# Where five pieces of work stand in a fused transformer layer: first tile of the last pass transposed on TensorE, last output projection between quarters of the second MLP product, chunk 1's norms ahead of the Wo load, sums taken later

**Profiler page.** One profiled execution on the slowest core, in us unless ns is written; L12 is line 12 of the kernel. 1 busy time (PEld: TensorE's weight loads), 2 busy tenths in 40 slices (PEclk: granted clock), 3 DMA queues, 4 the chain that ended last, 5 costly groups with the idle time before them and its releaser, 6 DMA issues.

```text
span 3014.5 us, 50598 instructions; the slowest of 8 cores (2996.9 to 3014.5 us)
## 1 busy us (share of the span) xinstructions
PE 2865.3 (95%) x16993; PEld 1609.1 (53%) x17106; DVE 1838.7 (61%) x3112; ACT 1028.4 (34%) x1885; POOL 158.0 (5%) x292
## 2 busy tenths in 40 slices
PE   5799999888999998989999899999999999999999
PEld 2465566555567665766676344444444444444444
DVE  2688788864565665656665555555555655555653
ACT  1565566453323322333233222222222222222221
POOL 0111111110000000000000000000000000000000
PEclk8999999999999999999999999999999999999999
DMA  9887777476656565766667622222222222222122
GB/s 223 157 176 174 169 176 173 120 158 196 231 184 199 190 194 176 215 182 204 200 220 209 178 64 63 52 48 60 64 64 53 53 56 60 64 63 53 46 53 53
DMA packets 504615, 397.31 MB, mean 132 GB/s; under 512 B 353572, under 2 KB 398756, under 8 KB 503080
## 3 DMA queue, kind: packets, MB, share of 16 engines
q1 hardware_dynamic: 494376, 368.90, 44.4%
q0 software_dynamic: 9984, 25.17, 5.7%
HBM read 280.70 MB, written 83.90 MB: 121 GB/s over the span
## 4 chain that ended last, share of the span: by engine, by line
PE 56%; DMA 20%; DVE 11%; issue 6%; SPq 6%; ACT 1%; DVEq 1%; POOL 0%; ACTq 0%; POOLq 0%
PE P L1023 15%; PE P L1002 15%; PE P L1009 15%; DMA prep<-uT 4%; DMA prep<-gT 4%; DMA prep<-dT 4%; PE P L883 3%; SPq L448 2%; DMA x2r<-scr_x 2%; PE P L837 2%; PE P L855 2%; DVE psums L1377 2%; DMA scr_x<-hb 1%; PE P L942 1%; DVE prep L1382 1%
## 5 line engine op out<-in xcount | busy, mean ns | idle before, releaser
L1002 PE MATMUL P<-Gw,xqT 128*128 128x512 fp8e4 x2048 | 485.5, 380 | 12.4 <-DMA xqT<-xq 11.2
L1009 PE MATMUL P<-Uw,xqT 128*128 128x512 fp8e4 x2048 | 484.0, 379 | 0.0
L1746 ACT ACTIVATE sg<-P,gs 128x512 f32<-128x512 f32 x256 | 175.9, 687 | 831.2 <-PE P L1002 756.3
L942 PE MATMUL P<-PJ,hid 128*128 128x512 bf16 x2000 | 447.5, 381 | 2.5
L1023 PE MATMUL P<-Dw,pT 128*128 128x512 fp8e4 x2048 | 447.1, 379 | 0.0
L1718 ACT ACTIVATE hid<-P,fcb_s 128x256 bf16<-128x256 f32 x512 | 214.9, 471 | 456.0 <-PE P L855 444.8
L1534 DVE TENSOR_TENSOR pbuf<-sg,P 128x512 f32<-128x512 f32 x256 | 175.1, 684 | 294.3 <-PE P L1009 291.1
L1002 PEld LDWEIGHTS P<-Gw,xqT 128*128 128x128 bf16 x2048 | 200.6, 98 | 255.6 <-issue 15.4
L1009 PEld LDWEIGHTS P<-Uw,xqT 128*128 128x128 bf16 x2048 | 200.5, 98 | 242.1 <-issue 0.8
L1023 PEld LDWEIGHTS P<-Dw,pT 128*128 128x128 bf16 x2048 | 200.4, 98 | 241.6
L942 PEld LDWEIGHTS P<-PJ,hid 128*128 128x128 bf16 x2048 | 200.0, 98 | 235.8 <-issue 6.1
(11 more groups left out here) (119 smaller groups left out, 3016.7 us busy)
## 6 DMA issues: line engine op xcount, KB each, us to landing
prep<-gT SPq DMA_DIRECT2D x128, 256.0 KB, 3.7
prep<-uT SPq DMA_DIRECT2D x128, 256.0 KB, 3.7
prep<-dT SPq DMA_DIRECT2D x128, 256.0 KB, 3.7
xr<-x SPq DMA_DIRECT2D x32, 512.0 KB, 5.3
scr_x<-hb SPq DMA_DIRECT2D x32, 512.0 KB, 4.0
x2r<-scr_x SPq DMA_DIRECT2D x32, 512.0 KB, 6.7
xp<-x SPq DMA_DIRECT2D x32, 512.0 KB, 7.1
scr_x<-xp SPq DMA_DIRECT2D x32, 512.0 KB, 4.2
```

The lines of the kernel that those rows point to most:

```text
L942: mm = t.matmul(out=bank[:], lhsT=hid[:, (kc + 16) % 32, 128 * j:128 * (j + 1)], rhs=PJ[:, kc, 512 * n:512 * (n + 1)], start=(kc == first) ...
L1002: mm = t.matmul(out=GB[n % 2][:], lhsT=xqT[i % 2][:, kc, :], rhs=Gw[:, kc, 512 * n:512 * (n + 1)], start=(kc == 0), stop=(kc == KC - 1))
L1009: mm = t.matmul(out=UB[n % 2][:], lhsT=xqT[i % 2][:, kc, :], rhs=Uw[:, kc, 512 * n:512 * (n + 1)], start=(kc == 0), stop=(kc == KC - 1))
L1746: a.activation(out=sg[k % 2][:], in_=(P[0], P[1])[n % 2][:], func=AF.Silu, scale=gs[i % 2][:]).then_inc(f_sg, 1)
```

**Old kernel.**

| what | value |
|---|---|
| time, median of 3 runs | 3023.57 us (3018.39 to 3077.82) |
| profiled execution, its own time | 3016.03 us |
| span in the trace, slowest core | 3014.5 us |
| TensorE busy | 2865.3 us, 95% of the span |
| VectorE busy | 1838.7 us, 61% |
| ScalarE busy | 1028.4 us, 34% |
| GpSimd busy | 158.0 us, 5% |
| busy share of the DMA engines, 57 to 115 us | 0.97 |
| the same, 1630 to 1680 us | 0.95 |
| the same, 1680 to 3014 us | 0.25 |

**Computes.**

```python
h = _layernorm(x) * (1 + ca) + sa                    # per sequence, from silu(c) @ wmod
# _L0_attn_ref(h):
xn = layer_norm(h, ln1_w, ln1_b)
q, k, v = xn @ q_w.T + q_b, xn @ k_w.T + k_b, xn @ v_w.T + v_b     # 16 heads of 64
q, k = elu(q) + 1, elu(k) + 1
kv = einsum('bhnd,bhne->bnde', k, v)                 # per token, over the heads
attn = einsum('bhnd,bnde->bhne', q, kv) / einsum('bhnd,bnd->bhn', q, k.sum(axis=1))[..., None]
y = h + attn @ o_w.T + o_b
y = y + gelu(layer_norm(y) @ fc_w.T + fc_b) @ proj_w.T + proj_b
x = x + ga * y
h = _layernorm(x) * (1 + cb) + sb
# ternary weights (scale: mean of |w|), activations rounded to 8 bits by row
gate, up = silu(bitlinear(h, w_gate)), bitlinear(h, w_up)
x = x + gb * bitlinear(gate * up, w_down)
```

**Patch.** It does five things. First, GpSimd issues the load of `Wo` after chunk 1's reciprocal roots instead of before them, and VectorE computes chunk 1's norms in one go, ahead of chunk 0's products (`ln_chunk(1)`); TensorE begins a chunk's first product when half of its transposed input is there. Second, in the first MLP chunk the last attention chunk's products move from slots 0, 3, 6, 9, 12 to slots 5, 7, 9, 11, 13. Third, the last output projection moves from ahead of the second MLP product to behind its first quarter, which runs in banks P4 to P7. Fourth, the sum over the partitions of the weights' absolute values moves from slot 4 to slot 9 of its chunk on TensorE, and behind that chunk's first 16 background steps and its norm bias on VectorE. Fifth, TensorE transposes the first tile of the last pass inside the last product of the GELU MLP, ScalarE copies it out, and the load of the up weights (`Uw`) is issued half a first product earlier, all of it ahead of the gate weights.

```diff
-    OAFTER = (3, 6, 9, 11)
+    OAFTER = (4, 6, 8, 10)
...
+    P0B = [P[4], P[5], P[6], P[7]]
+    p0free = [(at_mask, 8 * NX), (at_mask, 8 * NX), (at_num, 4 * NX), (at_rec, 4 * NX)]
...
-    pfirst = [(at_mask, 8 * NX), (at_mask, 8 * NX), (at_num, 4 * NX)] + [xuse[u] for u in xlast]
+    pfirst = [(pj_t, u + 1) for u in range(3)] + [xuse[u] for u in xlast]
...
+                    s.wait_ge(fc_mm, 32 * (NP - 1) + 16)
+                    for i in range(4):
+                        s.dma_start(out=Uw[:, :, 1024 * i:1024 * (i + 1)],
...
                     s.wait_ge(fc_mm, 32 * NP)
...
-                        if c == NP - 1 and j == 0:
-                            tr_q(0)
...
                     if c < 0:
                         g.wait_ge(wk_in, 16)
                         w_load(Wq, "qT", wq_in)
+                    if c == 0:
                         g.wait_ge(wq_in, 16)
                         w_load(Wo, "oT", wo_in)
...
-                t.wait_ge(ev_out, 8 * c + 8)
+                t.wait_ge(ev_out, 8 * c + 4)
...
+                                if sl == 0 and b == 0 and kc == 4:
+                                    t.wait_ge(ev_out, 8 * c + 8)
...
-                if u == 0:
-                    attn_S(a0)
-                elif u in (3, 6, 9):
-                    attn_ND(a0 + u // 3 - 1)
-                    attn_S(a0 + u // 3)
-                elif u == 12:
-                    attn_ND(a0 + 3)
+                if u in (7, 9, 11, 13):
+                    attn_ND(a0 + (u - 7) // 2)
+                if u in (5, 7, 9, 11):
+                    attn_S(a0 + (u - 5) // 2)
                 fc_use(0, u, xbank("f", 0, u))
                 if u in OAFTER:
                     o_use(NX - 2, OAFTER.index(u))
-            for n in range(4):
-                o_use(NX - 1, n)
...
             t.wait_ge(gelu_out, 32)
-            banks = [pbank("p", 0, u) for u in range(4)]
             for k, r in enumerate(PJPART):
                 t.wait_ge(pj_in[r], 16)
+                if k == 1:
+                    for n in range(4):
+                        o_use(NX - 1, n)
...
-                    if c == CS + 1 and u == 4:
+                    if c == CS + 1 and u == 9:
                         t.wait_ge(sum_step, 1)
...
+                        if c == NP - 1 and u == 3:
+                            pj_mms(c, u, bank, FCORD[:24], FCORD[0], FCORD[31])
+                            t.wait_ge(f_xq, 1)
+                            for kc in range(KC):
+                                tr = t.transpose(out=TR[:, 128 * kc:128 * (kc + 1)],
+                                                 in_=xq[:, 128 * kc:128 * (kc + 1)],
+                                                 identity=ident[:])
+                            tr.then_inc(ptr_mm, 1)
+                            mm = pj_mms(c, u, bank, FCORD[24:], FCORD[0], FCORD[31])
...
-            UB = [P[2], P[4]]
-            t.wait_ge(pj_t, 4 * NP)
+            UB = [P[4], P[2]]
             for i in range(NT + 1):
-                if i < NT:
-                    t.wait_ge(f_xqT[i % 2], 16 * (i // 2 + 1))
+                if i == 0:
+                    t.wait_ge(pev_out, 8 * NP + 1)
+                elif i < NT:
+                    t.wait_ge(f_xqT[i % 2], 16 * ((i + 1) // 2))
...
+            def ln_chunk(c):
+                i0, i1 = 2 * c, 2 * c + 1
+                for step in (ln_stats, ln_aggr, ln_center, ln_scale, ln_stats2, ln_aggr2,
+                             ln_nbias):
+                    step(i0)
+                    step(i1)
...
-            for i in range(2, 4):
-                ln_stats(i)
+            ln_chunk(1)
...
+            a.wait_ge(ptr_mm, 2 * NP + 1)
+            a.activation(out=xqT[0][:, :, :].rearrange("p k t -> p (k t)"), in_=TR[:],
+                         func=AF.Identity).then_inc(pev_out, 1)
```

More of the change, by code:

```diff
@@ L289, in build_nc @@
     pidx = {}
[L290 to L294, removed]
+    P0B = [P[4], P[5], P[6], P[7]]
+    p0free = [(at_mask, 8 * NX), (at_mask, 8 * NX), (at_num, 4 * NX), (at_rec, 4 * NX)]
+    for c in range(1, NP):
+        for u in range(16):
+            pidx[("f", c, u)] = len(puse)
+            puse.append((gelu_out, 32 * c + 2 * u + 2))
         for u in range(4):
@@ L601, in _ @@
                     x1_load(1)
+                    s.wait_ge(fc_mm, 32 * (NP - 1) + 16)
+                    for i in range(4):
+                        s.dma_start(out=Uw[:, :, 1024 * i:1024 * (i + 1)],
+                                    in_=scr_w8[1][:, 1024 * i:1024 * (i + 1)].rearrange(
+                                        "(k p) m -> p k m", p=128)).then_inc(u_in[i], 16)
                     s.wait_ge(fc_mm, 32 * NP)
@@ L606, in _ @@
                                         "(k p) m -> p k m", p=128)).then_inc(g_in[i], 16)
-                        s.dma_start(out=Uw[:, :, 1024 * i:1024 * (i + 1)],
-                                    in_=scr_w8[1][:, 1024 * i:1024 * (i + 1)].rearrange(
-                                        "(k p) m -> p k m", p=128)).then_inc(u_in[i], 16)
                 for pi in range(2, 6):
@@ L948, in _ @@
             t.wait_ge(gelu_out, 32)
-            banks = [pbank("p", 0, u) for u in range(4)]
             for k, r in enumerate(PJPART):
                 t.wait_ge(pj_in[r], 16)
+                if k == 1:
+                    for n in range(4):
+                        o_use(NX - 1, n)
                 for u in range(4):
-                    mm = pj_mms(0, u, banks[u], range(8 * r, 8 * r + 8), 0, 15)
+                    if k == 0:
+                        t.wait_ge(*p0free[u])
+                    mm = pj_mms(0, u, P0B[u], range(8 * r, 8 * r + 8), 0, 15)
                     if k == 3:
@@ L981, in _ @@
                     else:
-                        mm = pj_mms(c, u, bank, FCORD, FCORD[0], FCORD[31])
+                        if c == NP - 1 and u == 3:
[7 more added lines that the diff above has]
+                            mm = pj_mms(c, u, bank, FCORD[24:], FCORD[0], FCORD[31])
+                        else:
+                            mm = pj_mms(c, u, bank, FCORD, FCORD[0], FCORD[31])
                     mm.then_inc(pj_mm, 1)
@@ L998, in _ @@
                             t.wait_ge(u_in[n // 2], 16)
+                        if i == 0 and n < 2:
+                            t.wait_ge(pj_t, 4 * NP - 2 + 2 * n)
                         if k >= 2:
@@ L1079, in ln_aggr2 @@
                     v.wait_ge(ln_nb, i - 1)
+                    v.wait_ge(xn_out, i - 1)
                 v.bn_aggr(out=mv2[j][:], in_=sts[j][:]).then_inc(ln_ag2, 1)
@@ L1247, in _ @@
             for c in range(NX):
-                nxt = c + 1 < NX
+                nxt = 0 < c < NX - 1
                 att = c > 0
@@ L1252, in _ @@
                 i0, i1 = 2 * (c + 1), 2 * (c + 1) + 1
-                if not nxt:
+                if c == NX - 1:
                     p_obias(0)
@@ L1259, in _ @@
                     p_aggr(1)
-                else:
+                elif nxt:
                     ln_aggr(i0)
@@ L1297, in _ @@
                     ln_nbias(i1)
-                else:
+                elif c > 0:
                     p_nbias(0)
@@ L1336, in _ @@
             a0 = 4 * (NX - 1)
+            o_evac(NX - 2, 0)
             masks(a0)
+            o_evac(NX - 2, 1)
             for st in range(4):
@@ L1341, in _ @@
                     masks(a0 + st + 1)
-                o_evac(NX - 2, st)
+                if st < 2:
+                    o_evac(NX - 2, st + 2)
             for i in range(4):
@@ L1402, in pj_evac @@
                 hs = slice(512 * n, 512 * (n + 1))
-                bank = PB[pidx[("p", c, u)] % 6]
+                bank = PB[pidx[("p", c, u)] % 6] if c > 0 else P0B[u]
                 xs = x2r[i % 4][:, hs]
@@ L1491, in _ @@
                         p_aggr(i1)
+                    for q in parts[0]:
+                        bg_step(q)
+                    if nxt:
+                        p_nbias(i0)
+                        p_nbias(i1)
+                    for q in parts[1]:
+                        bg_step(q)
                     if c == CS + 1:
@@ L1499, in _ @@
                         v.wait_ge(sum_step, 3)
[L1500 to L1506, removed]
                 if nxt:
@@ L1534, in p_block @@
                 v.tensor_tensor(out=pb_[:, 512 * n:512 * (n + 1)], in0=sg[k % 2][:],
-                                in1=(P[2], P[4])[n % 2][:], op=ALU.mult).then_inc(f_p, 1)
+                                in1=(P[4], P[2])[n % 2][:], op=ALU.mult).then_inc(f_p, 1)
             def p_max(i, n):
@@ L1728, in xq_tile @@
                 a.wait_ge(f_q, i + 1)
-                if i > 0:
-                    a.wait_ge(f_xqT[(i - 1) % 2], 16 * ((i - 1) // 2 + 1))
+                if i == 1:
+                    a.wait_ge(ptr_mm, 2 * NP + 1)
+                elif i > 0:
+                    a.wait_ge(f_xqT[(i - 1) % 2], 16 * (i // 2))
                 a.activation(out=xq[:], in_=h2[:], func=AF.Identity, bias=nmag[:]
```

**Effect.** About level: a run takes 0.42% less time than it did.

The changed kernel took 3014.16 us in the median of 10 runs (3003.44 to 3455.74), the kernel before 3026.88 us in the median of 10. The ratio is 0.9958, with a 95% interval of 0.9939 to 0.9976, so about 12.7 us were gained, between 7 and 18 by the interval.

A forecast was written before the change was run, and what follows sets the result against it. TensorE, busy for 95% of the span and ending it, was taken as the bound, so only its waits could be won back: 11 us (last pass), 2 (sums), 0 (first MLP chunk), 5 (beginning), 18 off some 3019; 3001 us, between 2987 and 3013.

The forecast's parts named there:

- The last pass: Start of the last pass: TensorE's 10.7 us wait for the DMA transpose and its slow matmuls go; 11 us counted.
- The beginning: Up to attention's first step: the 7.4 us wait behind GpSimd goes, but Qd queues behind Kd; 5 us counted.
- The first MLP chunk: There the 7.6 us wait for Qd goes, but TensorE stops after three slots for the first GELU; nothing counted, within 4 us.
- the way to a slower kernel: First MLP chunk: four attention steps each exposing 4 us, GELU wait and slow matmuls cost some 25 us; about 3027 us.
- The sums: Chunk of the sums: the 6.5 us wait goes, the 4.0 us norm wait grows by what was saved; 2 us counted.
- The base: Whole kernel before the change: taken as some 3019 us, from which the 18 us were subtracted.

**Why the prediction was right in its direction and wrong in its size.**

The prediction was 3001 us, between 2987 and 3013, by a gain of 18 us from some 3019. Measured were 3014.16 us and a gain of 12.7. The time lies 13.2 us above: 7.9 us because the kernel before took 3026.88 us in the median of these runs and not 3019, and 5.3 us because the gain was smaller. The interval of the gain, 7 to 18 us, just reaches the predicted 18, so what each term was worth is read from the stretches of the trace and not from the whole time.

**The main cause of the outcome** is that TensorE transposes the first tile of the last pass itself and no longer waits for a DMA that does it; second to it is the work moved at the beginning. With the last-pass part alone the kernel took 0.9979 of the time before (6.3 us); with the other four parts and not this one 0.9983 (5.1 us); the intervals are 0.9962 to 0.9997 and 0.9967 to 0.9999. On the mean of the 8 cores the stretch from the last product of the GELU MLP to the first down product became 7.6 us shorter, the beginning up to the first output projection 4.6 us, and the two other places together 1.1 us.

**The last pass was the term that was mis-sized: 11 us were counted, 7.6 came.** The step that failed is that this wait was counted in full at the size it had on one core, with no wait behind it. The mechanism was right. TensorE waited for a DMA transpose, and afterwards ran its next matmuls at half speed. This is the kernel before on core 4, by stretch, with the columns: length, TensorE busy (instructions), granted clock, share and GB/s of the DMA engines.

```profile
1669.70:1680.40 10.70, 0.02 (x1) 0.70 1.10 274
1680.45:1684.00 3.55, 3.55 (x9) 0.50 1.05 278
1684.00:1700.00 16.00, 16.00 (x76) 0.99 0.82 272
```

The clock fell while TensorE stood, was 0.50 (1.2 of 2.4 GHz) for the first eight matmuls, 1.7 us more than the same eight took at full clock, and then came back. With the change it is 1.00 throughout this place. (TensorE's two clock levels are what the Trainium skill, "TensorE: Matmul & The Clock Gate", "What's actually happening", describes: half speed after idling, full speed after work. This trace agrees: 0.50 and 0.99.)

The size was read from one core, the slowest of eight, and no other core waited as long. The waits of TensorE for this transpose in the kernel before, cores 0 to 7 (us in total, times, longest):

```profile
PE P L1002 <- DMA xqT<-xq: 7.7, 2, 7.3
...
PE P L1002 <- DMA xqT<-xq: 8.7, 1, 8.7
...
PE P L1002 <- DMA xqT<-xq: 7.3, 1, 7.3
...
PE P L1002 <- DMA xqT<-xq: 7.0, 1, 7.0
...
PE P L1002 <- DMA xqT<-xq: 10.7, 1, 10.7
...
PE P L1002 <- DMA xqT<-xq: 6.8, 2, 6.3
...
PE P L1002 <- DMA xqT<-xq: 6.8, 2, 6.1
...
PE P L1002 <- DMA xqT<-xq: 10.2, 1, 10.2
```

The longest waits are 6.1 to 10.7 us with a mean of 8.0. Where they come from, and why they differ, ScalarE's and SyncE's rows of the kernel before show, here on core 4:

```profile
1662.66 1.15 ACT L1731 ACTIVATE xq<-h,nmag 128x1024 bf16<-128x1024 f32 x1 [18.32 <-DVE h L1474]
...
1670.94 3.87 SPq L565 DMA_TRANSPOSE xqT<-xq  x1
```

On every core the tile was quantised 5.9 us before TensorE ended the GELU MLP. But SyncE, busy with the weight loads and a store of x1, issued the transposition only 2.7 to 7.3 us later (mean 5.0), and beside these loads it took 7.8 to 9.2 us to land (mean 8.5), where the next ones took 3.0 to 3.3. The weights were not what TensorE waited for: on every core the first gate and up weights had landed before the GELU MLP ended, and the last of the rest 3.5 to 8.2 us after it, ahead of its use. Whether the same DMA transpose, issued at once or ahead of the loads, would have saved as much was not tested.

And a wait stood behind it that the prediction had not looked for. TensorE's waits for the first SILUs with the change, cores 0 to 7:

```profile
PE P L1018 <- ACT sg L1777: 2.7, 2, 1.4
...
PE P L1018 <- ACT sg L1777: 5.7, 2, 4.5
...
PE P L1018 <- ACT sg L1777: 2.4, 2, 1.2
...
PE P L1018 <- ACT sg L1777: 1.2, 1, 1.2
...
PE P L1018 <- ACT sg L1777: 1.6, 2, 1.2
...
PE P L1018 <- ACT sg L1777: 4.0, 2, 2.8
...
PE P L1018 <- ACT sg L1777: 2.5, 2, 1.3
...
PE P L1018 <- ACT sg L1777: 2.0, 2, 1.2
```

Their mean is 2.8 us. Of this 1.2 us stand in the second tile, where the kernel before had them too (1.0 to 1.2 us on each core), and the wait in the first tile is new, 1.5 us on the mean. The sum becomes 8.0 of waiting, plus 1.7 of slow matmuls, less 0.4 for the eight transposes (0.8 were counted), less 1.5 for the new wait: 7.8, against 7.6 measured. That the new wait comes from the last two stores of x1 was shown by moving ScalarE's wait for them behind the first tile's SILUs: it was gone on all 8 cores, and the stretch fell from 87.3 to 85.4 us.

**The beginning: 5 us were counted, 4.6 came.** The prediction said that TensorE's wait of 7.4 us behind GpSimd goes, but that Kd and Qd share the queues with the load of Wo, so that attention's first step can't come forward by as much. That is what the runs show: on the mean of the cores the wait that went was 5.9 us, a wait of 4.1 us for Qd is new, and attention's first step came forward by 2.9 us. The other 1.7 us of the 4.6 lie behind that step, where waits of 1.9 us for VectorE on seven cores are gone too; the 5 us were not added up from rows, so their size was in part luck. When the load of Wo, and with it the two transfers of `fc` weights that GpSimd issues next, was put behind Qd, the wait for Qd went, but attention then waited 3.6 to 7.2 us for Vg and the first output projection came 8.2 us later than with the change (four cores). These loads had to be paid somewhere. The first part moves the load, VectorE's norms and the start of TensorE's products at once, and no run tells them apart. The Trainium skill, "DMA: Bandwidth & Descriptors", "Issuing engines are not separate DMA queues", says that transfers of SyncE and GpSimd run on the same 16 engines and interleave. The runs fit it: SyncE's four Qd transfers had landed 11.9 us after the first was issued beside GpSimd's loads, and 4.6 us after it ahead of them (the same four cores). It also calls the time to initiate a DMA usually small beside the DMA itself. Here it was not: before the change SyncE took 18.2 us on core 4 to issue the four Kd transfers beside these loads, and the last had landed after 20.1 us; in the later chunks the same four were issued in 2.7 to 7.0 us.

**The first MLP chunk: nothing was counted, and 0.7 us were lost.** The prediction said that the wait of 7.6 us for Qd comes back as a wait for the first GELU, which the store of x2 holds, after three slots (a slot is 16 matmuls of the first product). That is what the trace shows: 7.6 us for Qd before and 7.9 us in slot 3 after, on the mean of the cores. With that store issued earlier the wait was 4.4 us and the chunk 3.8 us shorter than with the change. The attention steps, feared as the way to a slower kernel, cost little: one wait of 1.4 us. (By its own terms that way led to 3026 us, not 3027.)

**The sums: 2 us were counted, 1.8 came in this trace,** and with the first four pieces of work alone 0.2. The prediction said that the 6.5 us go and that the next wait, for the next chunk's norm, grows by as much. That holds on the mean of the cores: the wait for the sums was 3.7 us (6.5 on core 4) and went, and the wait for the norm grew from 5.7 to 9.0 us. With the norm computed ahead of the 16 background steps it was gone and the chunk took 56.6 us instead of 65.9 to 68.9, so it was VectorE's order that gave the gain back. Some 7.5 of these 11 us came back in the next chunks (four cores).

**The base** was taken as 3019 us, below the median of the three runs that was given (3023.57). No reason was given for it, and this is the second step that failed: 4.6 of the 13.2 us are its doing. Another 3.3 us is what the median of the ten runs lies above that of the three, which the prediction could not know. With the base at 3023.57 and the same 18 us the forecast would have been 3005.6 us, and the time would still lie 8.6 us above it.

Of the 5.3 us by which the gain fell short the stretches account for 4.7: 3.4 are the last pass, 0.7 the first MLP chunk, 0.4 the beginning and 0.2 the sums. What stays open: the means of 8 cores from one profile move by up to 3 us in long stretches that no part touches, so the parts below that size, the first MLP chunk and the sums, are told by their waits and not by their times.

**What to carry to other kernels.**

A wait read on one core is one draw, even where all cores run the same program: on the core shown here the wait for the transposition was 10.7 us where the mean was 8.0, the wait for the sums 6.5 where it was 3.7, and the wait for the norm 4.0 where it was 5.7. Read it on all cores before it goes into a sum. For each wait that a change takes away, look up what the engine needs next and when that is ready: here three of four waits came back as another, and the one place with nothing large behind it gave most of the gain. The bulk load that was moved did not get cheaper; it slowed the transfers that it then lay beside.

**What the runs showed of the hardware.**

Issuing took long while bulk loads ran. The four Kd transfers of 128 KB each were issued in 18.2 us beside GpSimd's loads of Wo and of `fc`, the first MLP weights, in 6.5 us when most of them went out before these, and the eight loads of 1 MB ahead of the last pass kept SyncE's queue busy for 28 us in the changed kernel, with the x1 stores behind them:

```profile
1634.75 13.89 SPq L605 DMA_DIRECT2D Uw<-scr_u  x4
1648.75 14.32 SPq L610 DMA_DIRECT2D Gw<-scr_g  x4
1663.16 6.53 SPq L624 DMA_DIRECT2D scr_x<-xp  x2
```

Each of the last four of these eight loads was issued within 0.3 us of the landing of the load four places before it, on all 8 cores, as if no more than four were under way at a time. The stores of x1 behind them, and before the change the DMA transpose, stood in the queue meanwhile.
